# Subtracting the gate maxima ahead of the norm factor, with first comparisons and one load moved up

**Trace summary.** The page is one execution under the profiler, slowest core; times in us unless marked ns, Lnnn a source line. Parts: engine busy times, 40 slices in busy tenths (PEclk is TensorE's granted clock), DMA queues, the critical chain, the costliest instruction groups (busy, mean ns, idle before and its releaser), DMA issues.

```text
span 477.4 us, 8390 instructions
## 1 busy us (share of the span) xinstructions
PE 443.9 (93%) x2600; PEld 376.3 (79%) x2600; DVE 317.9 (67%) x813; ACT 212.6 (45%) x523; POOL 198.4 (42%) x222
## 2 busy tenths in 40 slices
PE   8999344799999999999999999999999999999993
PEld 7887233788888888888888888888888888888993
DVE  3888798784677467746774677467656765674551
ACT  2478698042554255424532453345234524442331
POOL 4544400510835182518252815281538153814242
PEclk9999755799999999999999999999999999999998
DMA  8984844241425351625161517150715081504142
GB/s 275 362 279 154 287 185 183 57 157 55 80 56 152 72 80 50 178 53 78 45 194 42 84 34 212 30 84 28 219 34 78 23 220 38 85 12 45 13 49 29
DMA packets 35667, 52.46 MB, mean 110 GB/s; under 512 B 3009, under 2 KB 28994, under 8 KB 35138
## 3 DMA queue, kind: packets, MB, share of 16 engines
q1 hardware_dynamic: 22946, 34.89, 21.9%
q0 software_dynamic: 12288, 17.08, 21.1%
q10 hardware_dynamic: 416, 0.27, 0.2%
HBM read 35.17 MB, written 16.92 MB: 109 GB/s over the span
## 4 chain that ended last, share of the span: by engine, by line
PE 88%; DVE 8%; POOL 1%; ACT 1%; issue 1%; POOLq 0%; DVEq 0%
PE bank L932 37%; PE wide L949 23%; PE wide L953 12%; PE bank L750 4%; PE bank L811 3%; DVE over L1190 3%; PE wide L836 3%; PE wide L944 2%; PE bank L907 1%; DVE cand L1201 1%; DVE x_all L1106 1%; PE bank L755 1%; PE bank L994 1%; DVE w1lo L1370 1%; POOL rs L511 1%
## 5 line engine op out<-in xcount | busy, mean ns | idle before, releaser
L949 PE MATMUL wide<-w2both,hhi 128*128 128x512 f32 x480 | 176.1, 400 | 0.0
L533 POOL DMA_INDIRECT out_dram<-ysb,sidx x64 | 104.4, 1631 | 115.4 <-DVE ysb L1381 90.6
L689 ACT ACTIVATE hraw<-bank 128x512 f32<-128x512 f32 (+1 forms) x136 | 77.7, 571 | 132.6 <-PE bank L932 128.2
L953 PE MATMUL wide<-w2both,hlo 128*128 128x256 f32 x480 | 134.3, 280 | 0.0
L525 POOL DMA_INDIRECT xg<-xn_rows,gidx x64 | 65.5, 1023 | 132.3 <-issue 81.2
L1362 DVE CAST hhi<-hraw 128x512 fp32r<-128x512 f32 (+1 forms) x136 | 57.9, 425 | 79.4 <-ACT hraw L689 77.6
L949 PEld LDWEIGHTS wide<-w2both,hhi 128*128 128x128 f32 x480 | 90.5, 188 | 19.3
L1364 DVE TENSOR_TENSOR hlo<-hraw,hhi 128x512 fp32r<-128x512 f32 (+1 forms) x136 | 90.3, 664 | 4.7
L953 PEld LDWEIGHTS wide<-w2both,hlo 128*128 128x128 f32 x480 | 90.3, 188 | 3.5
L932 PE MATMUL bank<-xlo,w1hi 128*128 128x512 f32 (+1 forms) x268 | 80.5, 381 | 0.0
L932 PE MATMUL bank<-xhi,w1lo 128*128 128x512 f32 (+1 forms) x268 | 80.2, 380 | 0.0
(11 more groups left out here) (178 smaller groups left out, 435.3 us busy)
## 6 DMA issues: line engine op xcount, KB each, us to landing
raw<-in_w_dram SPq DMA_DIRECT2D x16, 1024.0 KB
xn_rows<-x_all SPq DMA_DIRECT2D x4, 1060.0 KB, 3.9
x_all<-in_x_dram SPq DMA_DIRECT2D x8, 512.0 KB, 9.6
raw<-in_x_turned_dram SPq DMA_DIRECT2D x8, 512.0 KB, 9.3
out_dram<-x_all SPq DMA_DIRECT2D x8, 512.0 KB, 4.9
xg<-xn_rows,gidx POOLq DMA_INDIRECT x64, 3.2
out_dram<-ysb,sidx POOLq DMA_INDIRECT x64
ctxT<-in_ctx_turned_dram ACTq DMA_DIRECT2D x1, 256.0 KB, 3.6
```

Source lines behind the costliest of these rows:

```text
L533: pool.indirect_dma_start(out=out_rows, out_offset=at, in_=ysb[g][:, i, :], in_offset=None, compute_op=ALU.add).then_inc(rows_added, 16)
L689: act.activation(hraw[s % 2][:, 0:width], bank[s % 2][:, 0:width], ACT.Gelu).then_inc(gelu_done, 1)
L949: return pe.matmul(y[:, 0:2 * C], hhi[s % 4][:, at], w2both[:, j].rearrange("p a d -> p (a d)"), start=(j == 0), stop=(j == HC - 1), skip_ ...
L953: return pe.matmul(y[:, 0:C], hlo[s % 4][:, at], w2hi[:, j, :], start=False, stop=False, skip_group_check=True)
```

**Old kernel.**

| | before |
|---|---|
| time, median of 3 runs | 482.37 us |
| profiled execution: own time, span | 479.12 us, 477.4 us |
| TensorE (PE) busy | 443.9 us, 93% |
| DVE busy | 317.9 us, 67% |
| ScalarE (ACT) busy | 212.6 us, 45% |
| GpSimd (POOL) busy | 198.4 us, 42% |
| TensorE's granted clock, mean | 0.961 of full |

**Task.**

```python
x = x + xattn(layernorm(x), ctx)           # scores = q k^T, softmax, weights v; x is (4, 1024, 256), ctx (4, 64, 256)
x = x + ffn(layernorm(x))
# ffn, for B=4 batches, E=8 experts, cap = 2 * 1024 / 8 = 256
scores = einsum('BTC,CE->BTE', x, gate_w)
probs = softmax(scores, axis=-1)
top_p, top_idx = top_k(transpose(probs, (0, 2, 1)), cap)     # 256 tokens of each batch and expert
xin = take_along_axis(x[:, None], top_idx[..., None], axis=2)
h = gelu(einsum('BElC,ECH->BElH', xin, w1))
y = einsum('BElH,EHC->BElC', h, w2) * top_p[..., None]
out = zeros.at[b_idx, top_idx].add(y)
```

**Patch.** The gate values are no longer multiplied by the factor first: the maximum is taken and subtracted on the unscaled values, and the difference is multiplied by `rs2` afterwards, which is the same since the factor is positive. For the second half, the maximum and the subtraction stand ahead of the wait for the last factors. The first half's upper bits, first keys and first two comparisons stand there too; its lower bits come right behind the scaling of the second half. At the head, the second group of x is asked for ahead of the value weights and their bias, and the turned x of the first two groups keep their place around them as the diff shows.

```diff
             for g in range(NG):
                 sp.dma_start(xcols(g), x_g[:, g // GB, g % GB]).then_inc(x_loaded[g], 16)
-                if g < 4:
-                    load_turned(g)
-                if g == 0:
+                if g == 1:
                     sp.dma_start(wv_sb[:], Wv.rearrange("(k p) d -> p k d", p=P)).then_inc(v_loaded, 16)
                     sp.dma_start(bv_ext[:, 0:C], bv.rearrange("(a d) -> a d", a=1)).then_inc(v_loaded, 16)
                     sp.dma_start(wvT[:, :, 0:C], WvT.rearrange("(k p) d -> p k d", p=P)).then_inc(v_loaded, 16)
+                if g < 4:
+                    load_turned(g)
...
             def below_max(lo, hi, n):
+                dve.wait_ge(x1_ready, hi)
+                dve.tensor_reduce(gmax[:, lo:hi], gate_cols(lo, hi), AX.X, ALU.max).then_inc(soft, 1)
+                dve.wait_ge(soft, 3 * n + 1)
+                dve.tensor_tensor(logits[:, lo:hi], gate_cols(lo, hi), gmax[:, lo:hi].unsqueeze(2).to_broadcast([P, hi - lo, E]),
+                                  ALU.subtract).then_inc(soft, 1)
+
+            def scale_logits(lo, hi, n):
                 pr = prob[:].rearrange("p b c e -> p (b c) e")[:, lo:hi]
-                dve.tensor_tensor(logits[:, lo:hi], gate_cols(lo, hi), rs2[:, lo:hi].unsqueeze(2).to_broadcast([P, hi - lo, E]),
+                dve.wait_ge(soft, 3 * n + 2)
+                dve.tensor_tensor(pr, logits[:, lo:hi], rs2[:, lo:hi].unsqueeze(2).to_broadcast([P, hi - lo, E]),
                                   ALU.mult).then_inc(soft, 1)
-                dve.wait_ge(soft, 3 * n + 1)
-                dve.tensor_reduce(gmax[:, lo:hi], logits[:, lo:hi], AX.X, ALU.max).then_inc(soft, 1)
-                dve.wait_ge(soft, 3 * n + 2)
-                dve.tensor_tensor(pr, logits[:, lo:hi], gmax[:, lo:hi].unsqueeze(2).to_broadcast([P, hi - lo, E]),
-                                  ALU.subtract).then_inc(soft, 1)
...
                 if g == NG - 3:
+                    below_max(0, HALF, 0)
                     dve.wait_ge(rstd2, 1)
-                    below_max(0, HALF, 0)
+                    scale_logits(0, HALF, 0)
                 invert_sums(g)
                 add_attended(g)
             add_late(NG - 2)
             add_late(NG - 1)
-            over_sum(0, HALF, 0)
-            dve.wait_ge(rstd2, 5)
-            below_max(HALF, NC, 1)
-            dve.scalar_tensor_tensor(out=nb2[:].unsqueeze(2), in0=mean_cols(0, NC), scalar=-float(CS), in1=rs2[:].unsqueeze(2),
-                                     op0=ALU.mult, op1=ALU.mult).then_inc(nb2_ready, 1)
-            over_sum(HALF, NC, 1)
...
+            over_sum(0, HALF, 0)
+            below_max(HALF, NC, 1)
             dve.wait_ge(steps_set, ROUNDS + 2)
-            dve.wait_ge(normed, 6)
+            dve.wait_ge(normed, 3)
             upper_bits(0)
-            upper_bits(1)
             first_key(0)
             dve.wait_ge(key_ready[0], 1)
             compare(0, 0, 0)
             compare(0, 1, 0)
+            dve.wait_ge(rstd2, 5)
+            scale_logits(HALF, NC, 1)
+            dve.scalar_tensor_tensor(out=nb2[:].unsqueeze(2), in0=mean_cols(0, NC), scalar=-float(CS), in1=rs2[:].unsqueeze(2),
+                                     op0=ALU.mult, op1=ALU.mult).then_inc(nb2_ready, 1)
+            lower_bits(0)
+            over_sum(HALF, NC, 1)
+            dve.wait_ge(normed, 6)
+            upper_bits(1)
             first_key(1)
             dve.wait_ge(key_ready[1], 1)
             compare(1, 0, 0)
-            lower_bits(0)
             rounds(0)
```

**Outcome.** The kernel now needs 0.52% less time.

| | before | changed |
|---|---|---|
| median of 13 runs | 481.99 us | 478.96 us |
| profiled execution: own time, span | 479.12, 477.4 us | 479.06, 477.3 us |
| DVE busy | 317.9 us | 318.0 us |
| TensorE busy | 443.9 us, 93% | 445.1 us, 93% |

The ratio of the times is 0.9948, 95% interval 0.9933 to 0.9962: 2.5 us faster (1.8 to 3.2). Two of the 13 executions of each kernel were longer by over 1.5% (489.97 and 506.92 us before, 496.5 and 503.96 us changed), and the ratio and its interval are taken from the other eleven, whose medians are 481.02 and 478.82 us. The prediction said 480.7 us and a gain of 1.7 us.

A forecast was written before the change was run, and what follows sets the result against it. It took the vector engine to bound the path after attention and TensorE the head: 0.65 + 1.0 + 0.1, less 0.05 for a wait, gave 1.7 us saved and 480.7 us, 8 times in 10 between 479.5 and 482.2.

The forecast's parts named there:

- the maximum and the subtraction behind the last factors: After attention, on the vector engine: two operations leave the path behind the last factors, saving 0.65 us.
- upper bits, keys, two comparisons and lower bits: Vector engine: first half's upper bits, key cast and comparisons into idle time, about 1.0 us; lower bits under ScalarE's exponential, perhaps 0.1.
- It fits, tightly: Vector engine ahead of the last factors: about 1.7 us of moved work fits into 1.92 us of idle time.
- The way feared for a slower end: Comparisons in the idle time hold up GpSimd's short powers; saving eaten and about 0.8 us added, 483.2 us.
- I count zero: Head: second x frees the vector engine up to 1.4 us earlier, but TensorE bounds there, so gain zero.
- the value weights were still in time: Head: value weights should land just ahead of 12.27 us, before TensorE starts folding them at 13.15 us.
- What is saved should arrive whole: GpSimd waits for the vector engine's index list, so savings ahead of the first count at 59.70 us arrive whole.

**Why the prediction was wrong.**

Measured: 2.5 us faster (1.8 to 3.2), 478.96 us; forecast: 1.7 us, 480.7 us, with 479.5 as the lower end. The direction was right, and the size was not.

**What the change does on the vector engine: right.** The forecast took away the maximum and the subtraction behind the last factors (0.65 us) and moved upper bits, keys, two comparisons and lower bits into idle time, for 1.7 us together. From the scaling by the factors to the first index list the profiles have 30.38 us before and 28.66 us changed, 1.72 us less; with the vector work alone and the old loads it was again 28.66 us. The maxima alone gave 0.63 us. This is the main cause of the measured gain. Five operations put in its place took 1.59 us and returned 1.50 us on the same stretch.

**"It fits, tightly": right.** The idle time ahead of the factors fell from 1.92 to 0.30 us. The way feared for a slower end, that GpSimd's powers are held up by the comparisons beside them, showed in small: GpSimd's last two powers took 0.79 and 0.75 us where they had taken 0.71 and 0.71, the first of them beside the upper bits and the key cast, the second beside the comparisons. With only the maximum and the subtraction moved there, both stayed at 0.71 us. From attention's start to the scaling it took 35.14 us instead of 35.11. The Trainium skill, "GPSIMD Engine Reference", section "Specifications", says that GpSimd and the vector engine share their interfaces to SBUF, with contention when the vector engine runs a two-port mode or reads two SBUF inputs. The comparisons read two inputs, and 0.75 us beside them agrees; the subtraction reads two as well, and beside it the power stayed at 0.71 us. Which property of the instructions costs the time no run here shows.

**"I count zero" for the head: this step failed.** The forecast took TensorE as what bounds the head, since the chain of waits led through it in the one profile of the kernel before, and the value weights were still in time, which they were. But the first scores were scaled behind the statistics of the second x, and that x landed near 12 us. In three profiles with the old order, attention's first step (the second turn of probabilities) came 8.15 us after the second x was used, whether TensorE began to fold the keys into the query weights at 8.09 or 8.58 us; with the new order it came 11.66 us after that fold began. The profiled execution of the kernel before had the latest fold of the three, at 8.58 us, so TensorE was nearly as late as x and the wait hid behind it: 0.17 us between the two profiles. By the two distances the order is worth 0.52 us with a fold at 8.09 us and 0.82 us with the one at 7.88 us that another execution had; the second turn came at 20.27 us on average of three profiles with the old order and at 19.74 us with the new. That makes about 0.5 us, an estimate from few executions. The order of loads alone made the kernel 1.7 us faster (0.9 to 2.5), not zero. In its profile the fold began at 7.76 us and the second turn came 0.7 to 1.0 us ahead of those with the old order, where so early a fold would have waited for x.

**The sum.** 1.72 and about 0.5 us are 2.2 us, inside the measured 1.8 to 3.2, above the forecast, and as far apart as the medians 481.02 and 478.82 us are. Of the 1.7 us between the forecast 480.7 and the measured 478.96, the head is about 0.5. The rest is no step of the working but the number that it was taken from: the range was hung on 482.37 us, the median of three runs, where 13 executions of the kernel before gave 481.99 us and the eleven that the ratio is taken from gave 481.02, 1.35 us less. That three runs fell on the high side is luck, and here bad luck.

**"What is saved should arrive whole": true to the index list, not to the end of each execution.** In the two profiles compared, 1.87 us had been gained by the index list and 0.06 us was left at the first full layer. The stage between took 12.01 us before and 13.81 us changed. Over seven profiles it took either 12.0 us (four) or 13.7 to 13.8 us (three). In the first four TensorE's granted clock was back at full (2.4 GHz) between 88 and 89.5 us, in the others at 92, 93 and 94 us, and there its filler turns ran at half clock (1.2 GHz) on the path. Both kinds occur with the changed vector work (12.03 us in one profile) and without it (13.72 us in the unchanged vector work with the first scores moved up). So the late clock, which took the gain from the one profile, is nothing that only the changed kernel has; two of three profiles with all of the vector work moved had it, and one of four others, too few to say more. The Trainium skill, "TensorE: Matmul & The Clock Gate", section "What's actually happening", calls the warm-up variable from run to run of the same kernel. The returns from 88 to 94 us in these near-identical kernels agree with that as far as different kernels can.

**What stays open.** Whether an earlier start makes the late clock more or less frequent: seven profiles can't say. It could hold the part of the gain that the stages don't explain: they give 2.2 us of 2.5 for the whole change, inside its interval, but for the loads alone about 0.5 us on average, or 0.7 to 1.0 in the profiled execution, of a measured 1.7 (0.9 to 2.5). Also open is why the first fold matmuls took 1.13 us in some executions and 2.07 in others at full granted clock.

**What to carry to other kernels.**

A chain of waits names what ended last in one execution. Where a second engine is close behind (here 0.2 us), price the step by that engine's distance as well, since in other executions it leads. A base taken from three runs can be off by as much as the step: here it was 482.37 against 481.02 us. When two profiles end together, cut them at the same few rows and compare lengths: the change's part repeats to 0.02 us from kernel to kernel (28.66 twice, and 30.37 to 30.39 without it), and what chance gave or took stands in a stage of its own. Taking one wait away at the head may just move it (the first turn 0.53 us earlier, the second not at all), so follow it to the step that the long loop starts from.

**What the runs showed of the hardware.**

- After a stretch in which TensorE was mostly idle or short of work (its clock at 1.2 GHz by 55.5 us), the return to 2.4 GHz came between 88 and 89.5 us or at 92 to 94 us, with the same instructions on TensorE. The stage it falls in took 12.0 or 13.7 to 13.8 us, a difference as large as the gain of the vector work. In the late case of the changed kernel filler matmuls put there to keep the engine busy cost 1.76 us of the path themselves.
- In the profile of the changed kernel ScalarE began its first activation (L689) at 97.22 us, about a microsecond after the six matmuls it needs, and TensorE waited 0.93 us for it; before, the same microsecond stood ahead of the second one, off the path. TensorE waited 0.73 and 0.76 us for it in the two other profiles with a late clock. No run isolated it.
- GpSimd's power on two columns took 0.71 us with the vector engine idle or beside one subtraction, 0.79 us beside the subtraction, the upper bits and the key cast, and 0.75 us beside comparisons.
